# Gathering one of five one-hot chunks by GpSimd from a table in DRAM, in a graph network with a mixture of experts

## The chip, the cores and the metric

The kernel runs on one core of a Trainium2 chip. The metric is the time of the whole kernel on the device, in microseconds (us), as the median of several executions. The profile is one further execution, recorded by the hardware profiler.

## What is computed

The input is a graph of 1250 nodes with 512 features each and 40000 edges, sorted by target node `dst`. The features are normalised and rectified, a gate picks two of four experts for each node, each expert is two layers of a graph convolution, and the gated sum of the two experts is added to the input. Cut to what matters:

```python
h = jnp.maximum(_layernorm(x), 0.0)
gates = softmax(h @ gate_W + gate_b);  top_v, top_i = top_k(gates, 2)
def sage_conv(h, W_l, b_l, W_r):
    aggr = segment_sum(h[src], dst) * inv_deg
    return aggr @ W_l + b_l + h @ W_r
# per expert: h = relu(sage_conv(...)) twice, then
out = x + sum(selected expert outputs * top_v)
```

## The kernel before

The sum over edges is done as a product with a matrix `C` of edge counts (source by target), which the kernel builds first. The 40000 edges are cut into G = 64 groups of 625, and each group into CH = 5 chunks of 125 edges. Since the targets are sorted, the edges of one group reach only a narrow span of targets. For a chunk, `hotB` is a one-hot matrix of 125 edges by 128 source positions, and `hotA` a one-hot matrix of 125 edges by 10 x w columns (source tile and target within the group's span). Their product, summed over the five chunks, is the count of the group. The span w is 16, 26, 36 and 48 targets for the four quarters of the groups, so `hotA` is 160, 260, 360 and 480 columns wide.

The counting stage runs on all engines, each with its own order written out by hand:

- VectorE: `hots(g + 3)` writes the five `hotA` chunks of the group three ahead (L1060) and, in every second group, one `hotB` chunk (L1063). Then `add_counts(g)` (L1074) waits for the group's product and adds it into `C` at an offset loaded from `base_i` (L1071). Then `r_out` (L968) evacuates the products of other tiles that are due. In between stand the weights of the next expert: `w0_max` (L933) at g = 1, 13, 26, `w0_scales` at g = 3, 15, 28, `wr_low` (L950) at g = 6, 18, 33.
- ScalarE: `source_rows(g + 3)` writes the other `hotB` chunks (L679, L682), and `wr_high` at three places.
- TensorE: for each group first one or two half units of the product `h @ Wr` (`r_half`, six matmuls each, L1375), then the five matmuls of the count (`count`, L1356). It waits for `hot_ready`, `hotB_ready` and the reuse of its four PSUM slots (SLOTS = 4).
- GpSimd: it issues the weight loads (`load_pair`, L467, two DMAs of 1 MB each) when `wr_lo` says that the buffer `W32` is free, and does `all_max0` (L476), an all-reduce over partitions, when `w0_max` is done.
- SP: it issues the input loads, the zeroing of `C`, and the stores of the evacuated tiles.

Ahead of the stage lie the normalisation, the transposes, and `edge_columns` on VectorE, which computes the column numbers `col_c` of all edges. After it come the degrees and the aggregation. A flag, `flag_i`, chooses between this path and a slow one for other inputs. What the change touches on GpSimd before:

```python
            for e in range(1, E):
                pool.wait_ge(S["wr_lo"], e)
                load_pair(e)
                all_max0(e)
            pool.wait_ge(S["wr_lo"], E)
            load_pair(4)
```

Of the kernel before, what the change touches and what calls it, by code (L numbers as in the profile page):

```python
# [14 lines left out]
P = 128  # L15
# [11 lines left out]
def sage_moe_kernel(nc, x, src, dst, gate_W, gate_b, Wl, bl, Wr, out):  # L27
# [44 lines left out]
    with ExitStack() as ctx:  # L72
# [3 lines left out]
        def at(name, off, shape, dt):  # L76
            return nc.alloc_sbuf_tensor_at(name, shape, dt, offset=BASE + off)
# [4 lines left out]
        def sem(name):  # L82
            return ctx.enter_context(nc.semaphore(name))
# [8 lines left out]
        C_rest = at("C_rest", 0, [P, NT * CW], F8)  # L92
        unread = at("unread", 20480, [P, len(ACT_TILES), D], F32)
        hotA = at("hotA", 40960, [EP, SLOTS, CH, AW], F16)
        hotB = at("hotB", 60160, [EP, SLOTS, CH, P], F16)
        cts = at("cts", 40960, [P, 3, NPAD], F16)
        Wr16 = at("Wr16", 65280, [P, 2, 2, FC, D], F16)
# [48 lines left out]
        def sb(name, shape, dt, now=at_now):  # L146
            size = {F32: 4, I32: 4, F16: 2, F8: 1}[dt]
            for n in shape[1:]:
                size *= n
            off = now[0]  # L150
            now[0] += size + 31 & ~31
            return at(name, off, shape, dt)

        def early(name, shape, dt):

            return sb(name, shape, dt, early_now)
# [5 lines left out]
        ones32 = sb("ones32", [P, 1], F32)  # L162
        minmax = early("minmax", [G, 2], F32)
        row = early("row", [P, 2, G], F32)
        base_i = sb("base_i", [1, G], I32)
        chk3 = early("chk3", [1, 8], F32)
        flag_i = sb("flag_i", [1, 1], I32)
# [63 lines left out]
        def W0(e):  # L231
# [2 lines left out]
        gate_of = tab.ap().bitcast(F32)[:, :, 3]  # L234
        inv_of = tab.ap().bitcast(F32)[:, :, 4]

        R_dram = nc.dram_tensor("R_dram", [E, NT, P, D], F32, kind="Internal").ap()
        H_dram = nc.dram_tensor("H_dram", [E * N, 2 * D], F16, kind="Internal").ap()
        CT_dram = nc.dram_tensor("CT_dram", [N, NPAD], F16, kind="Internal").ap()
# [8 lines left out]
        ps_c = (ring[2].ap().bitcast(F16), ring[3].ap().bitcast(F16))  # L248
        ps_ct = (ps_z[0].ap().bitcast(F16), ps_z[1].ap().bitcast(F16))

        names = ("dst_in src_in consts_in b0bc_in out_init tab_pre w_in wb_in edges_split edges_T edges_cast "
                 "shi_int slo_int ident_ready ident16_ready iota_ready C_zero ones_ready flag_ready dve "
                 "bn_done sqrt_done xn_ready h16hi_ready h16lo_ready hT_ps hT_ready gwmax gwall gwscale gw_hi gw_lo "
                 "logits_ps C_first exp_done gates_done hot_ready counted added slow_hot "
# [9 lines left out]

        R_RUNS = [(e, t, t + HALF) for e in range(3) for t in (0, HALF)] + [(3, 0, 2), (3, 2, HALF), (3, HALF, NT)]
        r_in = [sem(f"r_in{k}") for k in range(len(R_RUNS))]
        ct_out = [sem(f"ct_out{k}") for k in range(3)]
        rest_out = [sem(f"rest_out{k}") for k in range(3)]
        csel_in = [sem(f"csel_in{k}") for k in range(3)]
# [30 lines left out]
        def act_rows(g):  # L300

            return ACT_B - g % 2
# [22 lines left out]
        def _(sp):  # L325
# [11 lines left out]
            sp.dma_start(gb[:], gate_b.partition_broadcast(P)).then_inc(S["consts_in"], 16)  # L337
            for e in range(E):
                sp.dma_start(b0bc[:, e, :], bl[e, 0, :].partition_broadcast(P)).then_inc(S["b0bc_in"], 16)
            sp.wait_ge(S["pre_ready"], 1)  # L340
            sp.dma_start(tab_dram.rearrange("(s p) c -> p s c", p=P), tab[:]).then_inc(S["tab_pre"], 16)

# [108 lines left out]
        def _(pool):  # L451
# [2 lines left out]
            nc.gpsimd.affine_select(out=ident[:], in_=ident[:], compare_op=ALU.not_equal, fill=1.0, base=0,  # L454
                                    pattern=[[-1, P]], channel_multiplier=1).then_inc(S["ident_ready"], 1)
            nc.gpsimd.iota(iota_i, pattern=[[1, AW]], base=0, channel_multiplier=0).then_inc(S["iota_ready"], 1)
            nc.gpsimd.memset(C3[:, 0, :].bitcast(F32), 0.0).then_inc(S["C_first"], 1)
            nc.gpsimd.memset(upper32[:], 1.0).then_inc(S["pre_ready2"], 1)
            pool.wait_ge(S["pre_ready2"], 1)
# [22 lines left out]
            nc.gpsimd.partition_all_reduce(gwmx[:, 1:2], gwmx[:, 0:1], P, bass.bass_isa.ReduceOp.max  # L482
                                           ).then_inc(S["gwall"], 1)
            all_max0(0)
            for e in range(1, E):
                pool.wait_ge(S["wr_lo"], e)
                load_pair(e)
                all_max0(e)
            pool.wait_ge(S["wr_lo"], E)
            load_pair(4)  # L490

# [25 lines left out]
                    in_offset=bass.IndirectOffsetOnAxis(ap=tab[:, i, 1:2], axis=0),  # L517
                    bounds_check=E * N - 1, oob_is_err=False).then_inc(hg_in[i % 2], 16)

            pool.wait_ge(S["flag_ready"], 1)  # L520
            need_slow = pool.value_load(flag_i[:], min_val=0, max_val=1)
            pool.wait_ge(S["tab_pre"], 16)
            pool.wait_ge(S["slots_ready"], 1)
            for s in range(NT):
# [273 lines left out]
        def _(dve):  # L798
# [15 lines left out]
            V.memset(tab[:, :, 2], SKIP).then_inc(S["pre_ready"], 1)  # L814
            dve.wait_ge(S["iota_ready"], 1)
            V.tensor_copy(iota16[:], iota_i)
            dve.wait_ge(S["ident_ready"], 2)
            V.tensor_copy(ident16[:], ident[:]).then_inc(S["ident16_ready"], 1)

# [47 lines left out]
            def edge_columns():  # L867
                dve.wait_ge(S["edges_T"], 1)
                V.tensor_copy(row[0:EP, 0, :], ring[3][0:EP, 0:G])
                link(V.tensor_copy(row[0:EP, 1, :], ring[3][0:EP, G:2 * G]))  # L870
                V.tensor_copy(base_i[:], row[0:1, 0, :])
                dve.wait_ge(S["edge_cols"], 2)
                for q, w in enumerate(SPANS):
                    gs = slice(q * QG, (q + 1) * QG)
                    ins = V.scalar_tensor_tensor(out=col_c[:, :, gs], in0=shi_c[:, :, gs], scalar=float(w),
                                                 in1=dst_c[:, :, gs], op0=ALU.mult, op1=ALU.add)
                link(ins)
                V.tensor_tensor(col_c[:], col_c[:], row[0:EP, 0:1, :].to_broadcast([EP, CH, G]), ALU.subtract)

            def edge_checks():  # L880
                mn, mx = row[0:1, 0, :], row[0:1, 1, :]
# [171 lines left out]
            scale_b0(0)  # L1053

            dve.wait_ge(S["C_zero"], 16)
            need_slow = dve.value_load(flag_i[:], min_val=0, max_val=1)

            def one_hots(u, gi, cols, first_b, width):
                for c in range(CH):
                    ins = V.tensor_scalar(hotA[:, u, c, 0:width], iota16[0:EP, 0:width], cols[:, c, gi], None,  # L1060
                                          ALU.is_equal)
                    if c >= first_b:
                        ins = V.tensor_scalar(hotB[:, u, c, :], iota16[0:EP, 0:P],  # L1063
                                              slo_c[:, c, gi], None, ALU.is_equal)
                return ins
# [9 lines left out]
                                ).then_inc(S["added"], 1)  # L1075

            def hots(g):
                one_hots(g % SLOTS, slice(g, g + 1), col_c, act_rows(g), NT * span_of(g)).then_inc(S["hot_ready"], 1)

            links_before = chain[0]  # L1080
            with dve.If(need_slow == 0):
# [230 lines left out]
        def _(pe):  # L1312
# [76 lines left out]
            with pe.If(need_slow == 0):  # L1389
                for g in range(G):  # L1390
                    for j in range(units_by(g - 1) if g else AHEAD, units_by(g)):
                        r_half(j)
                    pe.wait_ge(S["hot_ready"], g + 1)
                    pe.wait_ge(S["hotB_ready"], g + 1)
                    if g >= SLOTS:
                        pe.wait_ge(S["added"], g - SLOTS + 1)
                    count(g % SLOTS, True, True, NT * span_of(g)).then_inc(S["counted"], 1)
                pe.wait_ge(S["added"], G - 1)
# [246 lines left out]
```

## Time and profile before

| | |
|---|---|
| median of 3 runs | 622.09 us (618.59 to 622.43) |
| the profiled execution: time, span | 623.08 us, 621.3 us |
| TensorE busy | 559.9 us, 90% of the span |
| VectorE busy | 359.8 us, 58% |
| ScalarE busy | 263.5 us, 42% |
| GpSimd busy | 129.5 us, 21% |

The span runs from the first to the last instruction; the time of the execution holds 1.8 us more. Busy shares are means over stages with different limits: in the counting stage VectorE and ScalarE are busy far above their means, in the last third TensorE does nearly all. PE is TensorE's matmul, PEld its weight load, DVE VectorE, ACT ScalarE, POOL GpSimd, SP SyncE; POOLq and SPq are their DMA queues.

### The profile page before, as it was taken

How to read it: one execution, taken by the hardware profiler on the slowest of the kernel's cores; microseconds unless marked ns; L12 is line 12 of the kernel's file. 1: busy time of each engine (PE TensorE's matmuls, PEld its weight loads, DVE VectorE, ACT ScalarE, POOL GpSimd, SP SyncE). 2: the span in 40 equal slices, each digit the busy share in tenths (PEclk: the TensorE clock that was granted, in tenths of full speed). 3: DMA queues.
4: the chain of work that ended last, by engine and by line, in shares of the span. 5: the costliest groups of instructions: out<-in, count | busy, mean ns of one | idle time of the engine just before them, and what ended most of it. 6: DMA issues, size and time to landing. Idle time of an engine off the chain costs nothing.

```text
span 621.3 us, 9453 instructions
## 1 busy us (share of the span) xinstructions
PE 559.9 (90%) x2891; PEld 276.8 (45%) x2891; DVE 359.8 (58%) x893; ACT 263.5 (42%) x527; POOL 129.5 (21%) x129
## 2 busy tenths in 40 slices
PE   2369879899999899999989997999999999999991
PEld 2244445545544446654434443444444444444440
DVE  7787998999999595937869777123111111011110
ACT  4749897989997033525342421031111111111110
POOL 2010000001000000771020010343443433433311
PEclk9999998979999898999979999999999999999997
DMA  8836543415111595266575485889999999998951
GB/s 256 259 106 238 190 161 102 171 64 187 64 69 52 181 353 169 82 198 191 207 273 177 159 282 180 147 172 175 182 192 172 171 193 174 170 195 166 172 79 18
DMA packets 120253, 104.83 MB, mean 169 GB/s; under 512 B 89760, under 2 KB 89760, under 8 KB 120128
## 3 DMA queue, kind: packets, MB, share of 16 engines
q1 hardware_dynamic: 107120, 64.26, 41.9%
q0 software_dynamic: 13072, 39.75, 23.8%
q8 instruction: 39, 0.64, 0.4%
q14 instruction: 22, 0.18, 0.1%
HBM read 52.42 MB, written 32.45 MB: 137 GB/s over the span
## 4 chain that ended last, share of the span: by engine, by line
PE 66%; DVE 15%; DMA 5%; issue 5%; ACT 3%; DVEq 2%; SPq 1%; POOL 0%; POOLq 0%; ACTq 0%
PE ps_a L1580 18%; PE ring L1572 14%; PE ps_z L1375 7%; PE ring L1533 5%; PE ring L1356 5%; PE ring L1479 5%; PE ps_a L1375 4%; PE ps_a L1533 4%; DVE hotA L1060 3%; DMA W32b<-in_L_gnn_Wr_dram 2%; DVEq L1071 2%; DVE inv_bc L1133 1%; DMA xs<-in_x_dram 1%; DVE C L1074 1%; DMA CT_dram<-cts 1%
## 5 line engine op out<-in xcount | busy, mean ns | idle before, releaser
L1299 DVE SCALAR_TENSOR_TENSOR ahl<-ring,tab,ahl 128x512 f16<-128x512 f32 x23 | 17.3, 751 | 148.4 <-ACT ahl L770 148.4
L679 ACT ACTIVATE zt<-iota,nslo_c 125x128 f16<-125x128 f16 x288 | 90.3, 386 | 9.6 <-PE ring L1356 4.8
L1572 PE MATMUL ring<-h,csel 128*128 (+1 forms) x396 | 89.1, 379 | 0.0
L1375 PE MATMUL ps_z<-Wr,hT 128*128 128x512 f16 (+1 forms) x312 | 76.8, 387 | 5.2 <-DVE Rout L968 5.2
L1060 DVE TENSOR_SCALAR hotA<-iota,col_c 125x160 f16<-125x160 f16 (+3 forms) x320 | 72.9, 293 | 0.5 <-issue 0.5
L770 ACT ACTIVATE ahl<-ring,tab 128x512 f16<-128x512 f32 x23 | 15.8, 687 | 119.6 <-PE ring L1572 115.3
L1580 PE MATMUL ps_a<-W,agT 128*128 x276 | 63.3, 379 | 0.9 <-DMA agT<-ahl 0.9
L1580 PE MATMUL ps_a<-W,hsel 128*128 x276 | 63.2, 379 | 0.0
L580 POOL DMA_INDIRECT out_dram<-tb,tab x23 | 38.1, 1658 | 119.4 <-ACT tb L756 105.0
L1572 PEld LDWEIGHTS ring<-h,csel 128*128 128x128 f16 (+1 forms) x396 | 38.8, 98 | 46.7
L1533 PE MATMUL ring<-W0ab,aT 128*128 128x512 f16 (+1 forms) x264 | 58.1, 379 | 0.0
L1356 PE MATMUL ring<-hotA,hotB 125*128 125x160 f16 (+3 forms) x320 | 54.5, 301 | 3.2 <-DVE hotB L1063 3.2
L682 ACT ACTIVATE hotB<-zt,ones 125x640 f16<-125x640 f16 x64 | 49.6, 775 | 2.1
L1375 PEld LDWEIGHTS ps_z<-Wr,hT 128*128 128x128 f16 (+1 forms) x312 | 31.1, 101 | 37.5 <-DVE Rout L968 6.1
L1479 PE MATMUL ring<-C,y 128*128 128x417 f16 (+1 forms) x240 | 46.1, 348 | 1.0 <-DVE inv_bc L1134 0.9
L756 ACT ACTIVATE tb<-tb,tab 128x512 f32<-128x512 f32 x23 | 16.6, 722 | 70.5 <-DVE tb L1292 70.5
L1375 PE MATMUL ps_a<-Wr,hT 128*128 128x512 f16 (+1 forms) x168 | 43.1, 399 | 3.2 <-DVE Wr L950 1.9
L1356 PEld LDWEIGHTS ring<-hotA,hotB 125*128 125x128 f16 x320 | 30.2, 99 | 27.5 <-DVE hotB L1063 3.7
L1580 PEld LDWEIGHTS ps_a<-W,agT 128*128 128x128 f16 x276 | 26.7, 97 | 33.9 <-issue 1.3
L1580 PEld LDWEIGHTS ps_a<-W,hsel 128*128 128x128 f16 x276 | 27.0, 98 | 32.6
L1533 PEld LDWEIGHTS ring<-W0ab,aT 128*128 128x128 f16 (+1 forms) x264 | 26.7, 101 | 29.9
L1292 DVE SCALAR_TENSOR_TENSOR tb<-ps_a,sc,b1all 128x512 f32<-128x512 f32 x23 | 17.2, 750 | 35.9 <-PE ps_a L1580 35.9
(251 smaller groups left out, 688.3 us busy)
## 6 DMA issues: line engine op xcount, KB each, us to landing
W<-in_L_gnn_Wl_dram POOLq DMA_DIRECT2D x10, 1024.0 KB, 6.4
R_dram<-Rout SPq DMA_DIRECT2D x36, 256.0 KB
H_dram<-h SPq DMA_DIRECT2D x36, 256.0 KB
W<-in_L_gnn_Wr_dram POOLq DMA_DIRECT2D x6, 1024.0 KB, 9.2
h<-R_dram SPq DMA_DIRECT2D x4, 1024.0 KB
h<-R_dram SPq DMA_DIRECT2D x3, 1280.0 KB, 11.5
C<-C SPq DMA_DIRECT2D x1, 2925.0 KB, 12.6
CT_dram<-cts SPq DMA_DIRECT2D x9, 320.0 KB, 2.5
```

The source lines that it names most:

```text
L580: nc.gpsimd.indirect_dma_start(out=out, out_offset=bass.IndirectOffsetOnAxis(ap=tab[:, i, 2:3], axis=0), in_=tb[:, i % 2, :], in_offset=No ...
L679: nc.scalar.activation(absB[:, g % 2, c, :], iota16[0:EP, 0:P], ACT.Abs, bias=nslo_c[:, c, g:g + 1]).then_inc(S["absB_ready"], 1)
L682: nc.scalar.activation(hotB[:, u, 0:n, :], absB[:, g % 2, 0:n, :], ACT.Relu, scale=-1.0, bias=ones32[0:EP, :]).then_inc(S["hotB_ready"], 1)
L1060: ins = V.tensor_scalar(hotA[:, u, c, 0:width], iota16[0:EP, 0:width], cols[:, c, gi], None, ALU.is_equal)
L1292: V.scalar_tensor_tensor(out=tb[:, i % 2, :], in0=ps_a[i % 2][:], scalar=sc[:, ALPHA, bass.ds(e_i, 1)], in1=b1all[:, bass.ds(e_i, 1), :].r ...
L1299: V.scalar_tensor_tensor(out=ahl[:, 1, :], in0=ring[i % 2][:], scalar=inv_of[:, i:i + 1], in1=ahl[:, 0, :], op0=ALU.mult, op1=ALU.subtract ...
L1356: mm = T.matmul(ring[u][:, 0:width], hotB[:, u, c, :], hotA[:, u, c, 0:width], start=(start and c == 0), stop=(stop and c == CH - 1))
L1375: mm = T.matmul(ps_r[r % 3][0:ROWS[t], :], hT[:, b, f, t * P:t * P + ROWS[t]], Wr16[:, e % 2, a, f, :], start=(f == 0 and n == 0), stop=(f ...
L1479: return T.matmul(ring[i % SLOTS][:, 0:w], y[0:r, k, t, c * P:(c + 1) * P], M3[0:r, t, n0:n0 + w], start=start, stop=stop)
L1533: mm = T.matmul(l0_ring[k % L0_SLOTS][0:r, :], aT[:, b, f, t * P:t * P + r], W0(e)[:, a, f, :], start=(f == 0 and n == 0), stop=(f == FC - ...
L1572: mm = T.matmul(total[:], columns[0:ROWS[s], s, :], hrow(s, b), start=False, stop=(s == NT - 1 and b == 1))
L1580: mm = T.matmul(ps_a[i % 2][:], left[:, b, f, :], W1[:, bass.ds(e_i, 1), a, m, f, :].rearrange("p o d -> p (o d)"), start=(first and f == ...
```

## The change

A table `eye_dram` of 512 rows by 480 columns, row k being the one-hot row of column k, is made once: GpSimd numbers the rows, VectorE writes the table in SBUF (in the place that `hotA` has later), SP stores it to DRAM. VectorE casts the column numbers of the last chunk of every group to integers (`last_i`). In the counting stage GpSimd then gathers the fifth `hotA` chunk of each group, one row of the table for each of 125 edges, with an indirect DMA into `hotA`; rows are always 480 columns (960 bytes), whatever the group's span. VectorE writes the other four chunks. TensorE waits in addition for the gather of the group. GpSimd's weight loads and all-reduces of the stage move in between the gathers, at the places the diff shows; the wait for the flag and its load move ahead of them. SP's store of the table stands after the loads of `x`, of the gate and of `b0bc`, ahead of the store of `tab` and the zeroing of `C`. The diff, cut to its core, in the order of allocations, SP, GpSimd, VectorE (first microseconds, end of `edge_columns`, `one_hots` with `own = CH - 1` on this path) and TensorE (ahead of each count):

```diff
+        eye = at("eye", 40960, [P, 4, AW], F16)
+        last_i = sb("last_i", [EP, G], I32)
+        eye_dram = nc.dram_tensor("eye_dram", [4 * P, AW], F16, kind="Internal").ap()
...
+            sp.wait_ge(S["eye_ready"], 1)
+            sp.dma_start(eye_dram.rearrange("(k p) n -> p k n", p=P), eye[:]).then_inc(S["eye_out"], 16)
...
-            for e in range(1, E):
-                pool.wait_ge(S["wr_lo"], e)
-                load_pair(e)
-                all_max0(e)
+            pool.wait_ge(S["wr_lo"], 1)
+            load_pair(1)
+            def gather_hot(g):
+                if g >= SLOTS:
+                    pool.wait_ge(S["counted"], g - SLOTS + 1)
+                nc.gpsimd.indirect_dma_start(
+                    out=hotA[:, g % SLOTS, CH - 1, :], out_offset=None, in_=eye_dram,
+                    in_offset=bass.IndirectOffsetOnAxis(ap=last_i[:, g:g + 1], axis=0),
+                    bounds_check=AW - 1, oob_is_err=False).then_inc(hotg_in[g % SLOTS], 16)
+            pool.wait_ge(S["eye_out"], 16)
+            pool.wait_ge(S["last_ready"], 1)
+            pool.wait_ge(S["flag_ready"], 1)
+            need_slow = pool.value_load(flag_i[:], min_val=0, max_val=1)
+            with pool.If(need_slow == 0):
+                for g in range(G):
+                    gather_hot(g)
+                    if g in (4, 16, 29):
+                        all_max0(1 + (4, 16, 29).index(g))
+                    if g in (9, 21):
+                        pool.wait_ge(S["wr_lo"], 2 + (9, 21).index(g))
+                        load_pair(2 + (9, 21).index(g))
...
             pool.wait_ge(S["wr_lo"], E)
             load_pair(4)
...
+            dve.wait_ge(S["rows_ready"], 1)
+            link(V.tensor_copy(row_f[:], row_i[:]))
+            for k in range(4):
+                ins = V.tensor_scalar(eye[:, k, :], iota16[:], row_f[:, k:k + 1], None, ALU.is_equal)
+            ins.then_inc(S["eye_ready"], 1)
...
+                V.tensor_copy(last_i[:], col_c[:, CH - 1, :]).then_inc(S["last_ready"], 1)
...
-                    ins = V.tensor_scalar(hotA[:, u, c, 0:width], iota16[0:EP, 0:width], cols[:, c, gi], None,
-                                          ALU.is_equal)
+                    if c < own:
+                        ins = V.tensor_scalar(hotA[:, u, c, 0:width], iota16[0:EP, 0:width], cols[:, c, gi], None,
+                                              ALU.is_equal)
...
+                    pe.wait_ge(hotg_in[g % SLOTS], 16 * (g // SLOTS + 1))
```

## Rows read from the trace of the kernel before

**Rows 1.** Windows of two stretches: busy us of each engine (instructions), granted clock, DMA

```profile
126.00:135.00 9.00, 9.00 (x38) 4.37 (x37) 8.83 (x40) 7.17 (x15) 0.00 (x0) 0.72 0.15 52
...
135.00:168.00 33.00, 33.00 (x178) 17.44 (x176) 33.00 (x111) 32.48 (x88) 2.26 (x2) 1.00 0.36 128
```

**Rows 2.** Timeline of TensorE: start us, us, instructions [idle before, releaser]

```profile
53.89 0.51 PE L1356 MATMUL ring<-hotA,hotB 125*128 125x160 f16 x5
...
63.53 2.76 PE L1375 MATMUL ps_a<-Wr,hT 128*128 128x512 f16 x12 [1.27 <-DVE Rout L968]
...
67.73 1.47 PE L1375 MATMUL ps_z<-Wr,hT 128*128 128x512 f16 x6 [1.08 <-DVE Rout L968]
...
77.25 0.51 PE L1356 MATMUL ring<-hotA,hotB 125*128 125x160 f16 x5
...
83.83 0.51 PE L1356 MATMUL ring<-hotA,hotB 125*128 125x160 f16 x5
...
93.84 4.29 PE L1375 MATMUL ps_z<-Wr,hT 128*128 128x512 f16 x12 [3.96 <-DVE Rout L968]
...
109.08 0.72 PE L1356 MATMUL ring<-hotA,hotB 125*128 125x260 f16 x5
...
125.47 1.26 PE L1356 MATMUL ring<-hotA,hotB 125*128 125x260 f16 x5 [3.25 <-DVE hotB L1063]
```

**Rows 3.** Timeline of VectorE, from the start to the second hole and beyond

```profile
4.74 0.48 DVE L821 TENSOR_SCALAR W<-W 64x625 int32<-64x625 int32 x1 [1.24 <-DMA W<-in_src_dram]
...
38.86 0.18 DVE L871 CAST base_i<-row 1x64 int32<-1x64 f32 x1
...
61.65 0.93 DVE L1060 TENSOR_SCALAR hotA<-iota,col_c 125x160 f16<-125x160 f16 x5
...
62.50 0.31 DVE L1074 TENSOR_TENSOR C<-ring,C 128x160 f32 x1
...
71.24 2.34 DVE L950 SCALAR_TENSOR_TENSOR Wr<-W,sc,Wr 128x2048 f16<-128x2048 f32 x1
...
85.53 4.41 DVE L933 TENSOR_REDUCE wmx<-W 128x1 f32<-128x4096 f32 x1
...
102.43 2.34 DVE L950 SCALAR_TENSOR_TENSOR Wr<-W,sc,Wr 128x2048 f16<-128x2048 f32 x1
```

**Rows 4.** Timeline of GpSimd: load issues, a scatter and a gather

```profile
43.70 0.75 POOL L467 DMA_DIRECT2D W<-in_L_gnn_Wr_dram  x1
...
73.87 0.79 POOL L467 DMA_DIRECT2D W<-in_L_gnn_Wl_dram  x1 [12.29 <-DVE Wr L950]
...
251.68 2.65 POOL L503 DMA_INDIRECT tab_dram<-slot_src,slot_i  x1 [0.30 <-issue]
...
313.63 0.75 POOL L467 DMA_DIRECT2D W<-in_L_gnn_Wr_dram  x1
...
314.68 1.09 POOL L509 DMA_INDIRECT CTg<-CT_dram,tab  x1 [0.30 <-issue]
```

**Rows 5.** DMA issues at 43, 74, 313, 314 us (us to landing); all L509

```profile
W<-in_L_gnn_Wr_dram POOLq DMA_DIRECT2D x1, 1024.0 KB, 8.0
...
W<-in_L_gnn_Wr_dram POOLq DMA_DIRECT2D x1, 1024.0 KB, 8.8
...
W<-in_L_gnn_Wr_dram POOLq DMA_DIRECT2D x1, 1024.0 KB, 9.6
...
CTg<-CT_dram,tab POOLq DMA_INDIRECT x1, 9.8
...
DMA to landing us min/median/max: 3.7/5.2/9.8
```

**Rows 6.** Timeline of ScalarE, first reader of the fifth load pair

```profile
225.26 1.99 ACT L651 ACTIVATE W0ab<-W,sc 128x2048 f16<-128x2048 f32 x1
```

**Rows 7.** VectorE beside GpSimd: timeline at 251 us; L1060 at 105 us

```profile
251.13 2.34 DVE L974 SCALAR_TENSOR_TENSOR W0ab<-W,sc,W0ab 128x2048 f16<-128x2048 f32 x1
...
L1060 DVE TENSOR_SCALAR hotA<-iota,col_c x5: 269/449/593, 105.1 to 106.0; 125x260 f16<-125x260 f16 x5
```

More of the change, by code:

```diff
@@ L164, in sage_moe_kernel @@
         row = early("row", [P, 2, G], F32)
+        row_i = early("row_i", [P, 4], I32)
+        row_f = early("row_f", [P, 4], F32)
+        last_i = sb("last_i", [EP, G], I32)
         base_i = sb("base_i", [1, G], I32)
@@ L249, in sage_moe_kernel @@
         ps_ct = (ps_z[0].ap().bitcast(F16), ps_z[1].ap().bitcast(F16))
-        names = ("dst_in src_in consts_in b0bc_in out_init tab_pre w_in wb_in edges_split edges_T edges_cast "
+        names = ("eye_ready eye_out rows_ready last_ready dst_in src_in consts_in b0bc_in out_init tab_pre w_in wb_in edges_split edges_T edges_cast "
                  "shi_int slo_int ident_ready ident16_ready iota_ready C_zero ones_ready flag_ready dve "
@@ L266, in sage_moe_kernel @@
         r_in = [sem(f"r_in{k}") for k in range(len(R_RUNS))]
+        hotg_in = [sem(f"hotg_in{k}") for k in range(SLOTS)]
         ct_out = [sem(f"ct_out{k}") for k in range(3)]
@@ L456, in _ @@
             nc.gpsimd.iota(iota_i, pattern=[[1, AW]], base=0, channel_multiplier=0).then_inc(S["iota_ready"], 1)
+            nc.gpsimd.iota(row_i[:], pattern=[[P, 4]], base=0, channel_multiplier=1).then_inc(S["rows_ready"], 1)
             nc.gpsimd.memset(C3[:, 0, :].bitcast(F32), 0.0).then_inc(S["C_first"], 1)
@@ L484, in _ @@
             all_max0(0)
-            for e in range(1, E):
-                pool.wait_ge(S["wr_lo"], e)
-                load_pair(e)
-                all_max0(e)
+            pool.wait_ge(S["wr_lo"], 1)
[19 more added lines that the diff above has]
+                        load_pair(2 + (9, 21).index(g))
+            with pool.Else():
+                for e in range(1, E):
+                    if e > 1:
+                        pool.wait_ge(S["wr_lo"], e)
+                        load_pair(e)
+                    all_max0(e)
             pool.wait_ge(S["wr_lo"], E)
@@ L518, in gather_h @@
                     bounds_check=E * N - 1, oob_is_err=False).then_inc(hg_in[i % 2], 16)
-            pool.wait_ge(S["flag_ready"], 1)
-            need_slow = pool.value_load(flag_i[:], min_val=0, max_val=1)
             pool.wait_ge(S["tab_pre"], 16)
@@ L877, in edge_columns @@
                 link(ins)
-                V.tensor_tensor(col_c[:], col_c[:], row[0:EP, 0:1, :].to_broadcast([EP, CH, G]), ALU.subtract)
+                link(V.tensor_tensor(col_c[:], col_c[:], row[0:EP, 0:1, :].to_broadcast([EP, CH, G]), ALU.subtract))
+                V.tensor_copy(last_i[:], col_c[:, CH - 1, :]).then_inc(S["last_ready"], 1)
             def edge_checks():
@@ L1055, in _, with one_hots @@
             dve.wait_ge(S["C_zero"], 16)
+            dve.wait_ge(S["eye_out"], 16)
             need_slow = dve.value_load(flag_i[:], min_val=0, max_val=1)
-            def one_hots(u, gi, cols, first_b, width):
+            def one_hots(u, gi, cols, first_b, width, own=CH):
                 for c in range(CH):
-                    ins = V.tensor_scalar(hotA[:, u, c, 0:width], iota16[0:EP, 0:width], cols[:, c, gi], None,
-                                          ALU.is_equal)
+                    if c < own:
+                        ins = V.tensor_scalar(hotA[:, u, c, 0:width], iota16[0:EP, 0:width], cols[:, c, gi], None,
+                                              ALU.is_equal)
                     if c >= first_b:
@@ L1077, in hots @@
             def hots(g):
-                one_hots(g % SLOTS, slice(g, g + 1), col_c, act_rows(g), NT * span_of(g)).then_inc(S["hot_ready"], 1)
+                one_hots(g % SLOTS, slice(g, g + 1), col_c, act_rows(g), NT * span_of(g), CH - 1).then_inc(S["hot_ready"], 1)
             links_before = chain[0]
```

## The prediction

> **What bounds the kernel now.** I read the page first, for the totals, then the windows, to see which engine is full where the change acts, then the timelines of TensorE, VectorE and GpSimd in that stage, and last the DMA issues with their time to landing.
>
> The diff acts in one stage, the counting of the 64 edge groups. It has two parts. From 135 us on TensorE is busy without a gap, 33.00 of 33.00 us, with 178 matmuls at 11 a group, so 16 groups at 2.06 us; VectorE is full beside it and ScalarE nearly [rows 1]. Before that TensorE has gaps, though its steady pace is its own there too: from count 10 at 77.25 to count 14 at 83.83 us are 1.64 us a group at width 160, and 1.85 at width 260, where the count takes 0.72 instead of 0.51 us [rows 2]. The gaps are holes that VectorE leaves: at g = 1, 13 and 26 it does the 4.41 us `w0_max` [rows 3] with a maximum over the bias in one piece, some 5 us, and the next one-hots and evacuations come after it. TensorE then waits 1.27 and 1.08 us behind the first hole, 3.96 us behind the second and 3.25 us behind the third [rows 2], 9.6 us in all. After the second gap 12 matmuls take 4.29 us where 12 others take 2.76 us [rows 2], 1.5 us lost: the engine had stood idle and came back slower. After the third the granted clock is 0.72 over 9 us, 2.5 us lost [rows 1], partly at the lower of its levels (1.2 GHz).
>
> So VectorE sets the end only around its three holes. Between them, a shorter VectorE moves nothing.
>
> **What is removed.** One of five `hotA` instructions of each group. Five take 0.85 us from the first start to the next instruction at width 160 [rows 3], so one is worth 0.17 us, and more where it is wider. Sixty-four are at least 11 us of VectorE, but on the path lie only those between a hole's end and the release of TensorE: behind the first hole three (groups 4 to 6). Term: -0.5 us.
>
> **What is added on VectorE.** Four rows of `eye` and a small cast come in the first microseconds, where VectorE waits 1.24 us for the edges [rows 3]. Four 480-wide writes cost 0.7 us at the price of the 160-wide and 2 us at three times that, so up to a microsecond spills over, into a stretch in which VectorE's next data come from the load of `x`; I take nothing, and without that cover 0.8 us. The `last_i` cast lies directly ahead of `wr_low(0)`, for which TensorE waits. Nearest row: a cast of 0.18 us [rows 3], and a semaphore round beside it. Term: +0.3 us. `eye`'s 480 KB store stands on SP's queue after the loads of `x` and `b0bc`, ahead of the `tab` store and the zeroing of `C`; VectorE needs it only at the first one-hots. At the pace of a 2 MB load in 9 us it takes 2 us, in which nobody waits: nothing.
>
> **What is added on GpSimd.** 64 gathers of 125 rows of 960 bytes. The nearest row is a gather of `CTg`: 1.09 us of GpSimd and 0.30 us before it [rows 4], so 1.4 us a gather, below the 1.64 us of the fastest groups. Those gathers land 3.7 to 9.8 us after issue, 5.2 us in the median [rows 5]; with rows of 960 bytes in place of 2560 I take 4.6, between the least and the median. A gather may start when the count four groups earlier is over, so it has four groups less one count, 4 x 1.64 - 0.5 = 6.1 us at width 160 and more later. In steady state 4.6 us fit, and 5.2.
>
> **What is moved, and what is queued behind it.** GpSimd works in order, so each of its old waits now holds gathers. Three kinds:
>
> *Weight loads.* `load_pair(2)` is issued between gathers 9 and 10, after `wr_lo` reaches 2; `load_pair(3)` between 21 and 22. What does a gather cost behind a 2 MB load on the same queue? The trace has that case: the second half of a load, issued at 313.63 us, lands 9.6 us later, at 323.2; the gather issued at 314.68 [rows 4] lands after 9.8 us, at 324.5 [rows 5]. It came 1.25 us behind the load. Now the times. `wr_low(1)` ends at 73.58 us [rows 3], and with -1.0 us (six groups' one-hots ahead of it) and +0.3 us at 72.9. The load's first half is issued 0.29 us later and takes 0.79 us [rows 4]; the second lands 8.0 to 8.8 us after its issue [rows 5], I take 8.4: 82.4 us. Gather 10 lands at 83.6 us. TensorE comes to count 10 at 77.25 us in the trace, at 77.05 with +0.3 - 0.5, and stands still for 6.6 us. At the other load the same sum from the end of `wr_low(2)` (104.77 us [rows 3]) is 0.29 + 0.79 + 8.4 + 1.25 = 10.7 us, and TensorE is at count 22 4.3 us after that end (109.08 us [rows 2]): 6.4 us; I take 6.2, as VectorE will be a little earlier against TensorE by then. Terms: +6.6 and +6.2 us.
>
> These stalls take the place of others. In the trace TensorE has count 14 behind it when VectorE begins its second hole (85.53 us [rows 3]), uses up what is ready, and stops for 3.96 us. After a stall of 6.6 us at count 10 VectorE has caught up and waits for each count itself: its hole begins when TensorE has just done count 12, and counts 13 to 15 with their products, three extra units among them, fill the five microseconds. So too with the third hole, ahead of which TensorE stood at count 22. Terms: -3.96 and -3.25 us. The returns from idleness stay two, so the clock adds no term.
>
> `load_pair(1)` stands ahead of gathers 0 to 3. Its second half, issued at 43.70 us [rows 4], lands after 8.0 us [rows 5], at 51.7, and gather 0 about 53; count 0 begins at 53.89 [rows 2]. Nothing, with a microsecond to spare; at worst 1 us. `load_pair(4)` moves behind the last gather, near 200 us, and takes 10; its reader on ScalarE starts at 225.26 us [rows 6]. Nothing.
>
> *All-reduces.* Each waits for a `w0_max`, which VectorE ends 4.4 us into its hole; the gathers behind it start then. Behind the first two, counts 5 and 17 are far enough off. `all_max0(3)` stands behind gather 29: gather 30 is issued about 0.9 us after that `w0_max` and lands 4.6 us later, 9.9 us into the hole. TensorE is at count 30 about 8 us in (hole 5, one-hots of group 29 1.1, one group of 1.85). That is 1.9 us, and 1.0 by the least landing of 3.7 us; term: +1.4 us.
>
> **Sum**: +0.3 - 0.5 + 6.6 + 6.2 - 3.96 - 3.25 + 1.4 = +6.8 us. The profiled execution took 623.08 us (span 621.3 and 1.8 around it), so 629.9; the median of the runs shown is 622.09, 1 us lower, and gives 628.9. Between them I predict **629.5 us**, and 626 to 637 for this case alone: either stall shrinks by up to 1.5 us if the load, with less beside it, lands sooner, and each may cost 2.5 us more in slow matmuls.
>
> **Descriptor writing beside VectorE.** A scatter issued 0.55 us into a 2.34 us VectorE operation with two SBUF inputs took 2.65 us of GpSimd [rows 4, 7], and five `hotA` beside a load's issue had a median of 449 ns and a largest of 593 [rows 7], where five others take 0.17 us each. Yet a load's issue took 0.79 us amid one-hots at 73.87 us [rows 4]. I take the row that is nearest in place, so 1.09 us a gather, and keep 2.65 us for the third rival. The Trainium skill (SBUF — State Buffer, section "SBUF: two separate sides") warns that GpSimd cannot write a DMA's descriptors while VectorE runs an operation in a two-port mode, and that the DMA then looks blocked; the stretched scatter agrees with it, the load's issue does not. By that rule the time would be that of the third rival, not of my sum.
>
> **Rivals.**
> 1. *Loads do not hold the gathers* (chance 0.25). If gather 10 needs only its round trip, it is issued at 75.0 us and lands at 79.6: a stall of 2.6 us, and 2.4 us by the same sum at the other load, most of which the holes behind them give back. With -0.5 and +0.3: 620 to 624 us. For it: only that the trace has few such gathers. Against it: the one at 314.68 us.
> 2. *Faster by over 1%* (0.06). No gather is late, and the saved one-hots reach the holes: 0.5 us at the first, 0.3 at the second (two groups), 9 groups x 0.17 = 1.5 at the third; if that also spares both slow returns (1.5 and 2.5 us), -6.3 and 616 us. It decides at a landing of gather 10 before 77 us, 2 us after its issue, below the 3.7 us minimum.
> 3. *GpSimd's pace becomes the bound* (0.14). If every gather waits out a run of four one-hots, 1.09 + 0.7 + 0.3 = 2.1 us, it is only level with the groups; with the 2.65 us of the scatter it is 2.95 us, and 16 x 1.3 + 16 x 1.1 + 16 x 0.9 = 53 us come on top. Half-way, some 650 us. It decides where a gather costs GpSimd over 2.06 us. For it stand the stretched rows, against it the issue at 73.87 us.
>
> **How the numbers follow.** My own case has 0.55. Its 626 to 637 lie on both sides of 628.3, which is 1% above the median and about what a measurement of this kernel can tell from no change; a third of it falls below. Slower by over 1%: 0.37 + 0.14 = 0.51; within 1%: 0.18 + 0.25 = 0.43; faster 0.06. The range of 8 in 10 reaches down over rival 1 and leaves out rival 2 and most of rival 3: 620 to 640 us.
>
> **What would show it.** TensorE waits of over 5 us that end with a DMA at counts 10 and 22, the gather landing about a microsecond behind the load; the gaps of 3.96 and 3.25 us gone; from count 32 on the same 2.06 us a group; gathers at 1.0 to 1.1 us of GpSimd each. The prediction is wrong if gathers 10 and 22 land within 5 us of issue, if a gather costs 2 us or more, or if counts wait for gathers with no load ahead.

## The result, and the profile after

The changed kernel takes **633.04 us** (median of 4 runs, 632.24 to 634.99) where the kernel before takes 620.34 (617.88 to 622.43): a ratio of 1.0211, 95% interval [1.0158, 1.0264], so 12.7 us slower. The forecast was 629.5 us in a range of 620 to 640. The profiled span is 632.9 us against 621.3.

First the waits of TensorE from 40 to 215 us after (total, times, longest, us):

```profile
PE ring L1398 <- DMA hotA<-eye_dram,last_i: 17.3, 4, 7.6
...
PE ps_z L1417 <- DVE Rout L1008: 2.0, 3, 1.0
PE ps_a L1417 <- DVE Rout L1008: 1.1, 1, 1.1
PE ring L1398 <- DVE hotB L1105: 0.2, 1, 0.2
```

A wait that did not exist before, for the gather, leads the list with 17.3 us in four pieces; the waits behind VectorE's holes have shrunk. The timeline of TensorE says where:

```profile
64.35 2.76 PE L1417 MATMUL ps_a<-Wr,hT 128*128 128x512 f16 x12 [1.10 <-DVE Rout L1008]
68.25 1.47 PE L1417 MATMUL ps_z<-Wr,hT 128*128 128x512 f16 x6 [0.79 <-DVE Rout L1008]
70.64 0.51 PE L1398 MATMUL ring<-hotA,hotB 125*128 125x160 f16 x5 [0.92 <-DMA hotA<-eye_dram,last_i]
...
86.62 0.83 PE L1398 MATMUL ring<-hotA,hotB 125*128 125x160 f16 x5 [7.60 <-DMA hotA<-eye_dram,last_i]
87.24 2.77 PE L1417 MATMUL ps_z<-Wr,hT 128*128 128x512 f16 x6
...
92.58 0.51 PE L1398 MATMUL ring<-hotA,hotB 125*128 125x160 f16 x5
...
102.93 2.76 PE L1417 MATMUL ps_z<-Wr,hT 128*128 128x512 f16 x12 [1.02 <-DVE Rout L1008]
...
123.85 1.24 PE L1398 MATMUL ring<-hotA,hotB 125*128 125x260 f16 x5 [7.04 <-DMA hotA<-eye_dram,last_i]
...
130.39 0.72 PE L1398 MATMUL ring<-hotA,hotB 125*128 125x260 f16 x5
...
140.07 0.73 PE L1398 MATMUL ring<-hotA,hotB 125*128 125x260 f16 x5 [0.25 <-DVE hotB L1105]
143.86 0.71 PE L1398 MATMUL ring<-hotA,hotB 125*128 125x260 f16 x5 [1.77 <-DMA hotA<-eye_dram,last_i]
148.85 0.93 PE L1398 MATMUL ring<-hotA,hotB 125*128 125x360 f16 x5
...
219.29 1.18 PE L1398 MATMUL ring<-hotA,hotB 125*128 125x480 f16 x5
224.94 0.35 PE L1459 MATMUL ps_a<-C,ones 128*128 128x417 f16 x1 [4.48 <-DVE done_mark L1169]
```

The four gather waits are counts 5, 10, 22 and 30. Count 10 at 86.62 us answers to the one at 77.25 in [rows 2], count 22 at 123.85 to the one at 109.08. The second hole's gap is 1.02 us where it was 3.96, the third's 0.25 where it was 3.25. After each long wait two groups run slowly: 86.62 to 92.58 is 5.96 us where two groups take 3.29, and 123.85 to 130.39 is 6.54 us where they take 3.71. The windows show the clock (columns as in [rows 1]):

```profile
86.00:92.00 6.00, 5.38 (x20) 2.84 (x21) 2.38 (x9) 3.67 (x10) 1.33 (x2) 0.50 0.24 67
123.00:130.00 7.00, 6.15 (x21) 3.00 (x22) 2.41 (x8) 3.62 (x10) 1.64 (x2) 0.52 0.25 71
...
146.00:179.00 33.00, 33.00 (x178) 17.28 (x177) 33.00 (x94) 32.51 (x82) 21.19 (x16) 1.00 0.41 124
```

Granted clock 0.50 and 0.52, that is the lower level, 1.2 GHz, after TensorE had stood idle for 7 us. From 146 us on TensorE is full at its old pace, as in [rows 1]. And VectorE is as full as before, 33.00 of 33.00, with 94 instructions instead of 111.

Why the gathers are late, in GpSimd's timeline and in the DMAs issued from 74 to 84 us (form, count, KB each, median us to landing):

```profile
75.10 0.81 POOL L477 DMA_DIRECT2D W<-in_L_gnn_Wl_dram  x1 [1.78 <-DVE Wr L990]
75.90 0.80 POOL L477 DMA_DIRECT2D W<-in_L_gnn_Wr_dram  x1
77.01 1.33 POOL L502 DMA_INDIRECT hotA<-eye_dram,last_i  x1 [0.30 <-issue]
78.64 1.31 POOL L502 DMA_INDIRECT hotA<-eye_dram,last_i  x1 [0.30 <-issue]
...
138.57 0.35 POOL L486 PARTITION_ALL_REDUCE wA<-wmx  x1 [2.62 <-PE ring L1398]
139.38 1.28 POOL L502 DMA_INDIRECT hotA<-eye_dram,last_i  x1 [0.47 <-issue]
...
W<-in_L_gnn_Wr_dram POOLq DMA_DIRECT2D x1, 1024.0 KB, 8.8
...
hotA<-eye_dram,last_i POOLq DMA_INDIRECT x4, 8.2
```

The load's second half is issued at 75.90 and lands 8.8 us later, at 84.7. Gather 10 is issued at 77.01; count 10 starts at 86.62. Over all 64 gathers a landing takes 3.8, 4.6 and 9.4 us (least, median, most).

And why VectorE is not relieved, in its one-hots by shape (count, busy us, mean ns; first the kernel before, L1060, then after, L1102):

```profile
L1060 DVE TENSOR_SCALAR hotA<-iota,col_c 125x480 f16<-125x480 f16 x80 | 21.5, 327 | 0.0
...
L1060 DVE TENSOR_SCALAR hotA<-iota,col_c 125x160 f16<-125x160 f16 x80 | 14.9, 253 | 0.5 <-issue 0.5
...
L1102 DVE TENSOR_SCALAR hotA<-iota,col_c 125x480 f16<-125x480 f16 x64 | 20.5, 381 | 0.0
L1102 DVE TENSOR_SCALAR hotA<-iota,col_c 125x360 f16<-125x360 f16 x64 | 20.1, 372 | 0.0
L1102 DVE TENSOR_SCALAR hotA<-iota,col_c 125x260 f16<-125x260 f16 x64 | 15.7, 339 | 0.0
L1102 DVE TENSOR_SCALAR hotA<-iota,col_c 125x160 f16<-125x160 f16 x64 | 13.9, 307 | 0.5 <-issue 0.5
```

Before, the four shapes, from wide to narrow, had means of 327, 304, 286 and 253 ns. Together 256 instructions keep VectorE busy for 70.2 us where 320 took 72.9: a fifth of them is gone, and 2.7 us. (Neighbours overlap, so a mean is longer than the busy time of one, which went from 228 to 274 ns.)

**Where the 12.7 us lie.** In the two profiled executions count 63 starts 14.0 us later (205.32 to 219.29), the next stage 16.1 us later (208.80 to 224.94; 2.2 us of that is a longer wait for VectorE's last mark, 4.48 us for 2.30), the end 11.6 us. The 14.0 are, by the rows: waits for gathers +17.3; the second and third hole's gaps -5.9; the first hole's -0.5; slow groups after a return +1.2 (5.5 us against 4.3 before, 1.5 behind the second hole and 2.8 behind the third); and 0.9 at the very start, where 12 matmuls took 5.30 us and not 4.36. That makes 13.0. Most of the rest is that a group, where no wait stands ahead of it, begins some 0.17 us before the recorded end of the one ahead, so that each of the four waits costs that much more than the idle time it is listed with. The 4.5 us that come back later are at least in part no work of the change: 96 matmuls into `ps_a` took 416 ns on average in the execution before and 379 in the one after (2.9 us).

### The profile page after: what moved, and what is told of

The parts are those of the page before. It is cut to its first block, busy times and chain, and to the rows that moved or that the text cites. A ratio compares the mean times of both kernels' runs of the same rounds, so it can differ in the third digit from the quotient of the medians.

```text
span 632.9 us, 9589 instructions
## 1 busy us (share of the span) xinstructions
PE 560.3 (89%) x2891; PEld 276.9 (44%) x2891; DVE 358.1 (57%) x835; ACT 264.2 (42%) x527; POOL 213.6 (34%) x194
## 4 chain that ended last, share of the span: by engine, by line
PE 67%; DVE 13%; DMA 9%; issue 5%; ACT 3%; POOL 1%; DVEq 0%; SPq 0%; POOLq 0%; ACTq 0%
PE ps_a L1623 18%; PE ring L1615 14%; PE ps_z L1417 7%; PE ring L1398 6%; PE ring L1576 5%; DMA hotA<-eye_dram,last_i 5%; PE ring L1522 5%; PE ps_a L1417 4%; PE ps_a L1576 3%; DMA W32b<-in_L_gnn_Wr_dram 2%; DVE inv_bc L1175 1%; DVE Wr L990 1%; DMA CT_dram<-cts 1%; PE ring L1607 1%; PE ring L1612 1%
## 5 line engine op out<-in xcount | busy, mean ns | idle before, releaser
L502 POOL DMA_INDIRECT hotA<-eye_dram,last_i x64 | 84.4, 1319 | 63.8 <-PE ring L1398 35.9
L1341 DVE SCALAR_TENSOR_TENSOR ahl<-ring,tab,ahl 128x512 f16<-128x512 f32 x23 | 17.3, 751 | 148.9 <-ACT ahl L804 148.9
L713 ACT ACTIVATE zt<-iota,nslo_c 125x128 f16<-125x128 f16 x288 | 90.3, 387 | 22.4 <-PE ring L1398 17.3
L1398 PE MATMUL ring<-hotA,hotB 125*128 125x160 f16 (+3 forms) x320 | 55.2, 304 | 17.6 <-DMA hotA<-eye_dram,last_i 17.3
L1102 DVE TENSOR_SCALAR hotA<-iota,col_c 125x160 f16<-125x160 f16 (+3 forms) x256 | 70.2, 350 | 0.5 <-issue 0.5
L1417 PE MATMUL ps_a<-Wr,hT 128*128 128x512 f16 (+1 forms) x168 | 44.6, 410 | 3.2 <-DVE Wr L990 2.1
L1116 DVE TENSOR_TENSOR C<-ring,C 128x160 f32 (+3 forms) x64 | 30.9, 483 | 26.8 <-PE ring L1398 26.5
```

The lines of the kernel that those rows point to most:

```text
L502: nc.gpsimd.indirect_dma_start(out=hotA[:, g % SLOTS, CH - 1, :], out_offset=None, in_=eye_dram, in_offset=bass.IndirectOffsetOnAxis(ap=la ...
L713: nc.scalar.activation(absB[:, g % 2, c, :], iota16[0:EP, 0:P], ACT.Abs, bias=nslo_c[:, c, g:g + 1]).then_inc(S["absB_ready"], 1)
L1116: V.tensor_tensor(dest, ring[g % SLOTS][:, 0:NT * w].rearrange("p (t n) -> p t n", n=w), dest, ALU.add).then_inc(S["added"], 1)
L1398: mm = T.matmul(ring[u][:, 0:width], hotB[:, u, c, :], hotA[:, u, c, 0:width], start=(start and c == 0), stop=(stop and c == CH - 1))
L1417: mm = T.matmul(ps_r[r % 3][0:ROWS[t], :], hT[:, b, f, t * P:t * P + ROWS[t]], Wr16[:, e % 2, a, f, :], start=(f == 0 and n == 0), stop=(f ...
```

## The experiments

Two theories. *Late gathers*: the time goes because counts wait for gathers that are held up near the weight loads. *Company*: it goes because a gather's issue on GpSimd, or its traffic, slows the others. In each pair of figures below the ratio is to the kernel before.

**Loads left out, with and without gathers.**

```diff
                     if g in (9, 21):
                         pool.wait_ge(S["wr_lo"], 2 + (9, 21).index(g))
-                        load_pair(2 + (9, 21).index(g))
```

> The changed kernel without the weight loads 2 and 3 (experts 2 and 3 use the weights of expert 1 in their products with Wr); GpSimd's waits for wr_lo stay. With the loads on SP the gathers issued beside them still landed after 7.6 to 8.3 us, so the queue is not all of it. Theory A2 (a 2 MB load in flight fills the DMA engines, on whichever queue): with no load the gathers behind wr_lo land after 4 to 5 us, the waits at counts 10 and 22 are below 1.5 us, and the kernel takes 622 to 626 us. Rival (a gather issued in that stretch is late for another reason, its own pace or the tile stores): landings of 7 us and waits of 3 us or more remain, 627 us or more.

> The kernel before with the weight loads of experts 2 and 3 left out (their weights are then those of expert 1 again); it is the base line of the run with gathers and without loads, which stood at 616.8 us. Theory A (a gather costs time by waiting behind a load; without loads it costs a few us): the kernel before gains only what its loads cost VectorE, 615 to 619 us, so that gathers without loads are within 3 us of five chunks without loads. Theory B (loads burden the kernel before as well, and the low time of gathers without loads came from there): under 613 us.

Measured: with gathers 616.82 us, 0.9972 [0.9943, 1.0]; five chunks by VectorE and no such loads 619.21, 0.9975 [0.995, 1.0]. Waits of TensorE, and the gathers issued from 70 to 84 us, in the run with gathers:

```profile
PE ring L1394 <- DMA hotA<-eye_dram,last_i: 4.6, 4, 1.7
...
hotA<-eye_dram,last_i POOLq DMA_INDIRECT x7, 4.5
```

Without the loads the gathers land in 4.5 us and the waits shrink from 17.3 to 4.6 us (1.31 at count 10, 1.05 at count 22), though GpSimd still waits at the same places for `wr_lo`. The time lies below the 622 to 626 us that this theory expected. And with the loads out of both kernels the gathers cost nothing. The base line itself hardly moved, so the time does not come from the loads alone: it needs both.

**The loads on another queue**: SP issues them, each ahead of the store of a tile, first with GpSimd's wait for `wr_lo` kept, then without it.

```diff
+                if r in (7, 15):
+                    p = 2 + (7, 15).index(r)
+                    sp.wait_ge(S["wr_lo"], p)
+                    for k, (W, ew, l) in enumerate(PAIRS_W[p]):
+                        sp.dma_start(W32v[:, k], W[ew, l].rearrange("(c p) d -> p c d", p=P)).then_inc(S["w_sp"], 16)
...
-                        load_pair(2 + (9, 21).index(g))
```

> The changed kernel with one difference: the weight loads 2 and 3 are issued by SP (ahead of the stores of tiles 7 and 15), and GpSimd still waits for wr_lo between gathers 9 and 10 and between 21 and 22. Theory A (a gather stands behind the 2 MB load in GpSimd's DMA queue): gather 10 lands some 4.6 us after its own issue, so the TensorE waits for a gather at counts 10 and 22 fall from 7.6 and 7.0 us to 1 to 2 us each, part of the hole waits of 3.96 and 3.25 us comes back, and the kernel takes 625 to 628 us. Rival B (GpSimd's own wait for wr_lo makes the gathers late): the waits stay above 5 us, 631 to 635 us. Rival C (the pace of the gathers or their contention sets the time): the waits go, the time does not, 630 us or more.

> As the run with the loads on SP, and GpSimd does not wait for wr_lo between the gathers either. Theory A, with GpSimd's order as its second part: no count waits for a gather at 10 or 22; counts 5 and 30 (behind the all-reduces) may still wait 1 to 2 us; the hole waits are back at 3 to 4 us; 621 to 626 us. Rival B says that only this run, not the one before, loses the waits. Rival C: 630 us or more with no wait above 2 us.

Measured: 629.91 us, 1.0172 [1.0101, 1.0244], with the waits of counts 10 and 22 at 4.41 and 4.73 us, between what the two theories expected; and 626.02, 1.01 [1.0033, 1.0168]. The DMAs issued from 70 to 84 us in the second run, and its count 10:

```profile
W<-in_L_gnn_Wr_dram SPq DMA_DIRECT2D x1, 1024.0 KB, 9.8
...
hotA<-eye_dram,last_i POOLq DMA_INDIRECT x6, 7.6
...
82.29 0.51 PE L1400 MATMUL ring<-hotA,hotB 125*128 125x160 f16 x5 [3.25 <-DVE hotB L1107]
```

The gathers are now alone on GpSimd's queue, and those beside the load still land after 7.6 us in the median. So order within one queue is only part of it: from 78 to 84 us the engines that move the data are busy nearly without a gap with the 2 MB, whoever issued them.

Counts 10 and 22 still wait in the second run, 3.25 and 3.15 us. The profile puts the first of these waits down to a `hotB` of VectorE, but that one belongs to group 13; what group 10 needs from VectorE and ScalarE was done by 77.96 us. Its gather, issued at 73.72 us, landed 8.3 us later, at 82.0, and count 10 began at 82.29. So without GpSimd's wait for `wr_lo` each of the two waits is only 1.2 to 1.6 us shorter, and the intervals of the two ratios overlap. That neither count would wait, as was expected, missed.

**More places for the gathered chunk**: ten in place of four, so that a gather may be issued nine groups ahead. Loads and all-reduces move six groups down GpSimd's list, so that they are issued when they were.

```diff
+        spare = at("spare", 133120, [EP, 6, AW], F16)
+        def fifth(g):
+            k = g % 10
+            return hotA[:, k, CH - 1, :] if k < SLOTS else spare[:, k - SLOTS, :]
...
-                if g >= SLOTS:
-                    pool.wait_ge(S["counted"], g - SLOTS + 1)
+                if g >= 10:
+                    pool.wait_ge(S["counted"], g - 9)
...
-                    if g in (4, 16, 29):
+                    if g in (10, 22, 35):
...
-                    if g in (9, 21):
+                    if g in (15, 27):
```

> The changed kernel with ten places for the gathered chunk in place of four, so that a gather is issued nine groups ahead; the weight loads and all-reduces move the same six groups down GpSimd's order, so they are issued when they were. Everything else, the loads too, stays. Theory A (the time is lost because counts wait for late gathers): the 17 us of waits for a gather are gone, the holes' waits of some 8 us are back because VectorE's four one-hots beside gathers take as long as five without, and the time is 617 to 622 us. Theory B (gathers cost time by keeping VectorE company, waits aside): 626 us or more, without a wait for a gather.

Measured: 619.61 us, 0.9989 [0.9963, 1.0015]. The longest waits of TensorE from 40 to 225 us, and the one-hots:

```profile
PE ps_a L1465 <- DVE done_mark L1174: 4.8, 1, 4.8
PE ps_z L1423 <- DVE Rout L1013: 4.4, 3, 3.4
PE ring L1404 <- DVE hotB L1110: 3.2, 2, 1.7
PE ps_a L1423 <- DVE Wr L995: 2.1, 1, 2.1
PE ring L1404 <- DVE hotA L1107: 1.6, 1, 1.6
...
L1107 DVE TENSOR_SCALAR hotA<-iota,col_c 125x160 f16<-125x160 f16 (+3 forms) x256 | 68.5, 343 | 0.5 <-issue 0.5
```

No wait for a gather is left, with loads, gathers and all their traffic in place, and the loss of 2.1% is gone. But nothing is won either: a one-hot still takes 343 ns, and the holes' gaps are back (3.41 us at the second, 1.48 and 1.60 at and behind the third). Another 1.67 us stand at count 9, whose one-hots VectorE made after it had waited 2.72 us for the store of an earlier tile; in the run without gathers below that wait is 0.4 us. SP's copy of `x` into the output, 2500 KB ahead of the stores on SP's queue, was in flight until about 69 us (issued at 56.68 us, 12.3 us to landing); what part the gathers had in that wait, no run separates. Late gathers were the loss; company is why the gain failed to come.

**What the gain would have been**: four chunks, and the fifth filled once with zeros.

```diff
-                nc.gpsimd.indirect_dma_start(
-                    out=hotA[:, g % SLOTS, CH - 1, :], out_offset=None, in_=eye_dram,
-                    in_offset=bass.IndirectOffsetOnAxis(ap=last_i[:, g:g + 1], axis=0),
-                    bounds_check=AW - 1, oob_is_err=False).then_inc(hotg_in[g % SLOTS], 16)
...
+            nc.gpsimd.memset(hotA[:, :, CH - 1, :], 0.0).then_inc(S["filled"], 1)
```

> The changed kernel without the gathers: VectorE makes four chunks, the fifth stays zero (one fifth of the edges is left out), GpSimd keeps its order with the loads and all-reduces but issues no gather. This prices the saved one-hots alone. If a shorter VectorE moves only what lies between a hole and TensorE's release, the kernel is 2 to 4 us faster than before (616 to 618 us), and up to 6 us if returns at the lower clock are spared. VectorE's one-hots should take 0.17 us from start to start at width 160, some 58 us of busy time for 256 in place of 72.9 us for 320. Rival: VectorE sets the pace of the whole stage, then 10 us or more faster.

Measured: 614.2 us, 0.9915 [0.9886, 0.9944]. The one-hots are at their old durations, 296 ns in the mean, and VectorE spends 13 us less on them:

```profile
L1098 DVE TENSOR_SCALAR hotA<-iota,col_c 125x160 f16<-125x160 f16 (+3 forms) x256 | 59.8, 296 | 0.5 <-issue 0.5
```

**Company alone**: VectorE makes all five chunks, and 64 transfers that no count waits for go into spare places (a transfer waits for the one four before it, and TensorE for all of them at the end of the stage); once as GpSimd's gathers, once as plain loads of the same size by SP (the last line of the diff, in place of the gather).

```diff
-                    out=hotA[:, g % SLOTS, CH - 1, :], out_offset=None, in_=eye_dram,
+                    out=spare[:, g % SLOTS, :], out_offset=None, in_=eye_dram,
...
+                    sp.dma_start(spare[:, g % SLOTS, :], eye_dram[0:EP, :]).then_inc(hotg_in[g % SLOTS], 16)
```

> VectorE makes all five chunks as before, and the 64 gathers run at the same places into a spare buffer that nobody reads, so TensorE never waits for one. This prices the gathers' company alone. Theory of the port (writing the gathers' descriptors slows the one-hots of VectorE, which in the changed kernel take 350 ns each in place of 293): the one-hots take some 350 ns, VectorE has 18 us more to do, and as it is full from 135 us on, the kernel takes 8 to 18 us longer than before, 628 to 638 us. Rival (one-hots look longer but overlap): within 2 us of before.

> VectorE makes all five chunks, GpSimd issues no gather, and SP issues 64 plain loads of 125 rows of 960 bytes into the spare buffer, spread over its stores. The bytes are those of the gathers, but no descriptor is written by GpSimd. Theory of the port (it is GpSimd's writing of descriptors that slows VectorE's one-hots): hotA back at 290 to 295 ns, the kernel within 3 us of before, 618 to 624 us. Rival (the traffic of the transfers slows VectorE or the stage): hotA at 330 ns or more, 628 to 633 us.

Measured: 631.4 us, 1.0192 [1.0136, 1.0248], and 647.13, 1.0473 [1.0404, 1.0543]. The one-hots in the one and in the other, and the longest wait of TensorE in the other:

```profile
L1104 DVE TENSOR_SCALAR hotA<-iota,col_c 125x160 f16<-125x160 f16 (+3 forms) x320 | 83.4, 344 | 0.5 <-issue 0.5
```

```profile
PE ps_a L1464 <- issue: 23.1, 1, 23.1
...
L1106 DVE TENSOR_SCALAR hotA<-iota,col_c 125x160 f16<-125x160 f16 (+3 forms) x320 | 73.4, 305 | 0.5 <-issue 0.5
```

Beside GpSimd's gathers a one-hot takes 344 ns; beside the same bytes issued by SP 305, as in the kernel before with halved maxima (below), and near the 293 of before. So the stretch comes from GpSimd's issuing, not from the data on its way. The run with ten places shows it within one execution, because its last gather is issued well before its last one-hots:

```profile
179.49 1.27 POOL L507 DMA_INDIRECT hotA<-eye_dram,last_i  x1 [1.04 <-PE ring L1404]
...
179.90 1.46 DVE L1107 TENSOR_SCALAR hotA<-iota,col_c 125x480 f16<-125x480 f16 x4
...
186.94 1.09 DVE L1107 TENSOR_SCALAR hotA<-iota,col_c 125x480 f16<-125x480 f16 x4
```

Four one-hots of 480 columns take 1.46 us beside a gather's issue. At 186.94 us GpSimd has no more to issue in the stage, its last 2 MB of weights (issued from 183.07 us, landing 8.8 us later in the median) are still on their way, and four take 1.09 us, as in the run without gathers (1.10).

The times are a weaker witness. In the second run SP issues the last load at 213.7 us, and TensorE, which has to see the loads landed before it leaves the stage, stands still for 23.1 us. The profile's list of waits names no releaser; its view of the tile puts the wait down to these loads. It is of the experiment's own making, and the expectation missed it; the last count begins at 208.50 us, 3.2 us later than in the kernel before. In the first run the last count begins at 212.79 us, 7.5 us later. Behind it stand two gaps of TensorE that the profile names "issue" (4.6 and 2.8), 5.1 us more than the wait of 2.30 us there before. So about 7 of its 11.9 us are company.

**Would smaller holes make room?** `w0_max` cut into two halves, one group earlier each, its bias maximum after the next one-hots: in the kernel before, and in the changed one with the loads on SP.

```diff
-                    if g in (1, 13, 26):
-                        w0_max(1 + (1, 13, 26).index(g))
+                    for q in range(2):
+                        if g - q in (0, 12, 25):
+                            w0_part(1 + (0, 12, 25).index(g - q), q)
+                    if g in (2, 14, 27):
+                        b0_max(1 + (2, 14, 27).index(g))
```

> The kernel before with one difference: each w0_max on VectorE is cut into two halves one group apart (the first at g = 0, 12, 25, the second a group later) and the bias maximum one group after that, so that VectorE leaves holes of 2.2 us and not of 5. Theory (the end is set by VectorE's three holes alone, 9.6 us of TensorE's waits and two returns at the lower clock): the waits of 2.35, 3.96 and 3.25 us fall below 1 us each, and the kernel takes 606 to 612 us, 8 to 14 less than before. Rival (ScalarE, nearly full at 2.1 us a group, or TensorE's own pace takes over at once): 615 to 618 us.

> The changed kernel with the loads 2 and 3 on SP, no wait for wr_lo between the gathers, and the halved maxima. If the swap of a chunk is worth -6 us by the saved one-hots and +11 us by the company of the gathers whatever the holes are, this is 5 us above the kernel before with halved maxima, 611 to 617 us. If the saved one-hots are worth something only around the holes, nothing is left of the -6 us and it is 8 to 12 us above, 616 to 624 us.

Measured: 618.03 us, 1.0001 [0.9968, 1.0033], and 624.59, 1.0104 [1.005, 1.0158]. Both miss what was hoped for. In the first the second hole's gap stays at 3.46 us, since VectorE, a group earlier, now waits 2.1 us for the weights to land. In the second four waits for gathers remain, 12.2 us. No version with gathers that was run beats the kernel before.

**The loss taken apart**, in ratios times 620 us: four one-hots in place of five, alone, -5.3; company of gathers that come in time (the stretched one-hots and the late store), by the ten places against the four chunks, +4.6; gathers that come late, by the changed kernel against the ten places, +13.8. That the three add up to the changed kernel's own ratio (+13.1) follows from the way they are taken; what the runs show is the split. Differences of ratios from several chips carry about two us of uncertainty each.

## Why the prediction was right or wrong

- *Stalls behind the loads (+6.6 and +6.2).* The places, the cause in outline and the releasers were right: 7.60 and 7.04 us at counts 10 and 22. The step in error was the landing of gather 10, put at 83.6 us: it came at 86.4 (77.01 + 9.4). The load was issued at 75.10, not 73.2, as everything ahead ran 2 us later (0.9 of it from the slower start, 0.9 from a wait of VectorE for a tile's store), and the gather landed 1.7 us behind it, not 1.25. TensorE came to count 10 later too, at 79.0 and not 77.05, which hid most of that. The prediction put the delay down to the queue that load and gather share; the loads on SP showed that a gather beside a load lands late from another queue as well.
- *Holes replaced (-3.96 and -3.25).* Mostly right: 1.02 and 0.25 us stayed, so -5.9 instead of -7.2.
- *"The returns from idleness stay two, so the clock adds no term".* Two they stayed, but cost 2.7 and 2.8 us, against 1.5 and 2.8 by the starts of the groups (2.5 in the prediction, by the granted clock). The term was +1.2, nearly all of it at the first.
- *`all_max0(3)` (+1.4).* 1.77 us, with the cause as told: gather 30 is issued right behind the all-reduce.
- *"Behind the first two, counts 5 and 17 are far enough off".* Wrong at count 5, by 0.92 us; right at 17. Gather 5 was issued at 63.02 us, and count 5 began at 70.64. No weight load stood ahead of that gather, which was one of the signs by which the prediction called itself wrong; but SP's copy of `x` into the output, 2500 KB, was in flight from 58.19 us on and took 11.2 us to land. The prediction did not count it.
- *The cast (+0.3) and the table (nothing).* TensorE began its products of the stage at 42.52 us after and at 42.50 before: no cost. The 0.9 us lost on the 12 matmuls there isn't the change's: the kernel before without its weight loads took 5.30 us for them as well.
- *Removed one-hots (-0.5).* The gaps at the first hole shrank by 0.46 us. But rival 2 priced freed one-hots at -6.3 us when nothing is late, and the ten places made no gather late and did not get it.
- *Contention taken at nothing.* This is the step that failed outright. The rows were weighed for what VectorE does to GpSimd; a gather did cost more than the 1.09 us taken, 1.27 at least, but far less than rival 3's 2.65. What GpSimd does to VectorE got no term, although [rows 7] had five `hotA` beside a load's issue at a median of 449 ns. Company is worth some 5 us, nearly all of the possible gain.
- *Pace after 126 us.* Right: from count 32 to count 63 70.4 us after, 70.3 before.

So the size was off, +6.8 against +12.7 (14.0 at the last count of the profiled executions), by a sum of small terms, nearly all of one sign: 1.0 + 0.8 + 0.4 us on the three forecast stalls, 0.9 at count 5, 1.3 of holes not filled, 1.2 of clock, 0.7 for the start of a group behind each wait, and the 0.9 at the start that is not the change's; the cast's 0.3 did not come. That the time still fell into the range is in part luck: the room above the sum was made for slow matmuls, and they took only 1.2 us of it. Rival 1, loads that do not hold gathers, is excluded by the gathers' 8 to 9 us; rival 3 by 2.06 us a group.

The Trainium skill (SBUF — State Buffer, section "SBUF: two separate sides") says that the port pair which VectorE and GpSimd share is locked for a whole instruction by whichever begins first, a VectorE operation in a two-port mode or one of GpSimd, and that the other waits. The runs agree with a delay on both sides, though none shows the lock itself. A one-hot took 0.05 us more, 256 times, on an engine that is full; a gather took 1.27 us and not the 1.09 of the nearest other, 64 times, on one that has time to spare. The prediction weighed only the second.

## What to carry to other kernels

A small gather on a critical path has to be issued early enough for the landing it has beside the largest load in flight, here 9.4 us and not the 4.6 of the median (12.2 at most in the run with ten places, beside SP's copy of `x`); count the groups of lead against that, and add places until it fits. Work handed from VectorE to GpSimd's gathers is not free for VectorE: multiply the stretch of the instructions that stay by their number before counting the ones that go. A wait that an in-order engine passes without harm becomes a stall for everything that is later queued behind it.

## What the runs showed of the hardware that was not expected

- VectorE's one-hots take 343 to 354 ns in the mean beside GpSimd's gathers, 293 to 305 without them, also when the same bytes come through SP's queue.
- A gather of 117 KB lands in 4.5 us in the median with no load in flight, and in 7.6 beside a 2 MB load on another queue.
- In the kernels with four one-hots, also in the one without gathers, TensorE waits 4.5 to 4.8 us for VectorE's last mark of the stage, 2.30 before. In the timeline of VectorE after it stands as

```profile
222.53 0.17 DVE L1168 MEMSET ones_row<- 1x128 f32 x1
224.83 0.06 DVE L1169 MEMSET done_mark<- 1x1 f32 x1 [2.13 <-issue]
```

2.13 us in which VectorE waited for nothing that the profile shows. No run told what it is; it stays open, and so do the two "issue" gaps of the run whose gathers nobody waits for, where the last gather had landed at 208.7 us, long before the first of them.
